# A guard on the q and k norms moves from ScalarE to GpSimd, and every engine's order of work is laid anew

**Profile.** How to read it: one execution, slowest core, us unless ns; L and a number is a source line. 1 busy time by engine, 2 the same in 40 slices (tenths; PEclk the granted TensorE clock), 3 DMA queues, 4 the chain that set the end, 5 groups by cost and what they waited for, 6 DMA issues and landing times.

```text
span 172.7 us, 4332 instructions; the slowest of 8 cores (171.9 to 172.9 us)
## 1 busy us (share of the span) xinstructions
PE 160.7 (93%) x1532; PEld 141.3 (82%) x1532; DVE 120.7 (70%) x408; ACT 111.5 (65%) x291; POOL 69.5 (40%) x76
## 2 busy tenths in 40 slices
PE   6999988798899999989989999999998899999993
PEld 6988888576668989978947779878977798999992
DVE  4623939789989647557999966465586747988273
ACT  2120266178999999906899999896248377725630
POOL 0300199318998993831399944240131010010000
PEclk9999999999999999999999999999999999999999
DMA  6899999305020010000014000400000000001000
GB/s 137 216 301 316 313 337 325 147 0 123 21 46 0 4 31 4 4 4 0 0 25 104 0 0 4 96 0 4 2 0 0 6 0 0 0 4 32 0 0 30
DMA packets 3814, 11.38 MB, mean 66 GB/s; under 512 B 465, under 2 KB 1746, under 8 KB 3410
## 3 DMA queue, kind: packets, MB, share of 16 engines
q1 hardware_dynamic: 3376, 10.79, 21.8%
q10 hardware_dynamic: 418, 0.33, 0.8%
HBM read 8.99 MB, written 0.26 MB: 54 GB/s over the span
## 4 chain that ended last, share of the span: by engine, by line
PE 59%; DVE 13%; DMA 10%; ACT 9%; issue 3%; POOL 2%; SPq 1%; DVEq 0%; ACTq 0%
DMA pack_attn<-in_attn 10%; PE ps L792 9%; PE ps L687 4%; PE ps L672 4%; PE ps L648 4%; PE ps L501 4%; PE ps L498 4%; PE ps L658 4%; PE ps L499 4%; PE ps L626 3%; PE ps L724 3%; ACT spectra L913 3%; PE ps L633 2%; PE ps L494 2%; PE ps L680 2%
## 5 line engine op out<-in xcount | busy, mean ns | idle before, releaser
L521 PE MATMUL ps<-still 128*128 128x256 f32 x144 | 24.7, 316 | 1.5 <-DVE qT L1007 1.5
L521 PEld LDWEIGHTS ps<-still 128*128 128x128 f32 x144 | 20.7, 212 | 1.6 <-DVE qT L1007 1.5
L1365 POOL TENSOR_TENSOR rs<-rs,neg_half 128x2 f32<-128x2 f32 x8 | 5.5, 694 | 35.2 <-DVE rs L1014 35.1
L991 ACT ACTIVATE pack_experts<-ps,pack_experts 128x256 f32<-128x256 f32 x32 | 12.6, 475 | 8.9 <-PE ps L501 6.7
L913 ACT ACTIVATE spectra<-ps,peak 128x128 f32<-128x128 f32 x64 | 18.2, 399 | 0.2
L792 PE MATMUL ps<-pack_experts 128*128 128x128 f32 x128 | 16.1, 276 | 0.0
L792 PEld LDWEIGHTS ps<-pack_experts 128*128 128x128 f32 x128 | 15.2, 192 | 0.7 <-issue 0.5
L1403 POOL TENSOR_TENSOR t<-t,ss 128x512 f32<-128x512 f32 x12 | 12.4, 1040 | 5.9 <-ACT ss L878 5.7
L1360 POOL TENSOR_TENSOR wqkv_lo<-pack_attn,wqkv_hi 128x512 fp32r<-128x512 f32 x6 | 7.6, 1275 | 15.1 <-ACT wqkv_hi L826 15.1
L1180 DVE TENSOR_REDUCE peak<-ps 128x4 f32<-128x512 f32 x16 | 10.6, 683 | 4.0 <-PE ps L648 4.0
L1146 DVE TENSOR_REDUCE ss<-sq 128x8 f32<-128x512 f32 x16 | 10.7, 677 | 0.7 <-ACT sq L863 0.6
(11 more groups left out here) (216 smaller groups left out, 472.1 us busy)
## 6 DMA issues: line engine op xcount, KB each, us to landing
pack_experts<-in_experts SPq DMA_DIRECT2D x1, 2120.0 KB, 26.8
vskew<-arena SPq DMA_DIRECT2D x14, 130.0 KB, 2.3
pack_attn<-in_attn SPq DMA_DIRECT2D x1, 1280.0 KB, 17.2
pack_ffn<-in_ffn SPq DMA_DIRECT2D x2, 601.0 KB, 19.4
pack_attn<-in_attn SPq DMA_DIRECT2D x1, 1152.0 KB, 19.8
pack_filters<-in_filters SPq DMA_DIRECT2D x1, 768.0 KB, 7.6
pack_dft<-in_dft SPq DMA_DIRECT2D x1, 704.0 KB, 9.8
pack_rope<-in_rope SPq DMA_DIRECT2D x1, 640.0 KB, 12.0
```

The source lines that it names most:

```text
L521: last = mm(o[:, 0:CP], still[:, 0:P], still[:, 0:CP], start=True, stop=True)
L991: activation(eh[ring("exA", key, 4)][:, c, :], bank(stage, key, "h")[:, c * CP:(c + 1) * CP], ACT.Relu, bias=w["e_b1"][:, e, c:c + 1]).the ...
```

**Timings so far.**

- time, median of 3 runs: 174.85 us (174.31 to 175.94)
- span of the profiled execution, slowest core: 172.9 us (cores: 171.9 to 172.9)
- TensorE matmul busy: 160.7 us, 93%
- VectorE busy: 120.7 us, 70%
- ScalarE busy: 111.5 us, 65%
- GpSimd busy: 69.5 us, 40%
- chain that ended last, share by engine: TensorE 59%, VectorE 13%, DMA 10%, ScalarE 9%

**Task.**

```python
def l2norm(t):
    return t / jnp.clip(jnp.linalg.norm(t, axis=-1, keepdims=True), 1e-12)
...
qkv = h @ wqkv
q, k, v = jnp.split(qkv, 3, axis=-1)
...
q = l2norm(q) * qs
k = l2norm(k) * ksc
q, k = rotary_xpos(q, k)
o = local_attention(q, k, v)
o = o.transpose(0, 2, 1, 3).reshape(b, n, INNER)
x = x + o @ wo
```

**Change tried.** Before, ScalarE made the inverse norm in three activations: Relu(s - 1e-24), Ln(. + 1e-24), Exp(-0.5 .), that is max(s, 1e-24) to the power -1/2. After, it makes two: Ln(s + 1e-34) and Exp(-0.5 .), and GpSimd takes the minimum of the result and 1e12, into a row of `ss` of its own, before it multiplies. The orders of all four engines and the banks of TensorE are new; the number of fillers stays 72. The diff is cut: of the order tables the new lines of TensorE, ScalarE and GpSimd are shown (the old ones stand above, with the kernel).

```diff
 FRAME = 2 * WIN
 MASKED = -1e30
+LEAST_LOG, MOST_NORM = 1e-34, 1e12
...
 PROGRAM = {
     "tensor": """
...
+        warm.0 warm.5 warm.4 warm.2 warm.6 warm.0 warm.7 warm.2 warm.7 hyT.73 hyG.1 hyV.67 spec.2 cvA.6 warm.3
+        warm.5 cvB.70 hyG.6 warm.2 warm.7 spec.3 cvA.4 warm.0 warm.5 warm.3 warm.7 cvB.05 warm.7 warm.0 warm.2
+        warm.4 warm.4 warm.4 warm.0 warm.7 hyO.6 warm.4 warm.4 warm.1 warm.0 warm.5 warm.7 warm.4 warm.2 warm.3
+        warm.1 xT.1 warm.2 warm.6 warm.7 warm.5 qkv.4 qkv.3 xT.2 qkv.6 warm.5 qkv.0 qkv.5 warm.1 warm.4 qkv.7
+        qkv.1 qkt.4 qkv.6 qkv.2 qkt.4 sim.70 qkt.4 qkv.5 warm.1 qkv.3 pt.7 qkt.2 pt.1 sim.04 av.17 qkt.6 qkv.5
+        pt.2 qkt.0 pt.4 ot.7 sim.16 av.30 qkt.5 wo.2 qkt.1 ot.5 sim.02 wo.4 pt.3 pt.5 sh.6 pt.2 av.14 pt.0 ot.4
+        av.52 fT.6 wo.3 ot.1 w1.4 w1.2 w1.3 wo.4 warm.5 warm.2 sh.1 w2.3 warm.4 xT.4 warm.2 warm.5 warm.7 warm.0
+        fT.7 qkv.6 qkv.4 w1.2 w1.7 w1.5 qkv.6 qkv.2 w2.7 qkv.4 xT.0 qkt.7 qkv.6 qkt.1 qkv.5 sim.20 qkt.4 qkv.1
+        qkv.7 qkv.3 qkt.5 pt.6 sim.27 pt.6 qkt.4 qkv.0 pt.1 pt.7 qkt.5 av.31 av.45 ot.3 sim.20 ot.3 wo.1 wo.3
+        qkt.4 pt.5 sh.3 qkt.2 qkv.4 pt.6 sim.71 fT.0 av.25 warm.4 w1.6 pt.4 pt.1 w1.0 w1.7 ot.5 av.64 w2.1
+        warm.2 ot.0 warm.6 wo.7 warm.0 wo.4 zT.0 sh.3 warm.2 l1p.56 sc.27 warm.0 warm.5 warm.1 warm.4 warm.4
+        fT.0 warm.5 warm.1 warm.6 warm.4 warm.7 warm.7 warm.1 w1.6 w1.1 w1.3 zT.6 warm.0 w2.2 exA.0 exA.6 exA.7
+        exA.4 gate.0 zT.3 exA.2 l1p.17 exB.0 sc.31 exB.6 gT.5 exB.4 gb.5 exA.2 exB.7 exA.3 exA.5 exB.1 exB.2
+        zT.0 exB.3 exB.5 exA.7 exA.0 gate.1 exB.3 exA.2 exA.4 exB.5 exB.0 gT.7 exA.4 gb.2 exA.7 exB.4 exA.3
+        exB.6 exA.2 exB.1 exB.5 exB.2 warm.3 warm.3 warm.2 warm.7
     """,
     "scalar": """
...
+        hyT sd spec cvB split split spec split masks cvB xT split sq sq vc rn sq xT rn sq rn vc qkt sq vc qkt sq
+        rn ex qkt ex sq rn qkt pt pt sq split rn ex ex split qkt pt rn qkt vc ot pt rn split ex split qkt ex qkt
+        split split ot ex ex pt pt pt split pt split ot fT w1 ot w1 w1 xT fT sq sq w1 split w1 w1 rn sq rn vc xT
+        sq rn qkt vc qkt sq rn split rn sq ex vc qkt ex qkt sq pt rn ex ex sq pt pt qkt pt qkt ot rn rn ot ex
+        qkt ex pt qkt vc pt fT ex ex w1 pt pt w1 w1 ot split ot zT l1p sc fT w1 w1 w1 zT exA exA exA exA zT l1p
+        gate gT exA sc exA exA exA zT exA exA exA gate exA gT exA exA exA exA
     """,
     "vector": """
...
     "gpsimd": """
...
+        lnA lnA split rope0 split split lnA lnA split rsum kr rsum kr rsum kr rsum kr rsum kr rsum kr rsum kr
+        rsum kr split sh split split fl sh split split split rsum fl rsum kr kr rsum kr rsum kr rsum kr rsum kr
+        rsum split rsum kr kr split sh fl lnA split sh split fl lnA split lnA lnA
     """,
 }
...
+        "hyT_sb": ("hyT", 2), "spec_sb": ("spec", 2), "sd_sums": ("sd", 1), "cvZ_sb": ("cvB", 1), "xT_sb": ("xT", 1), "log_sb": ("rn", 1), "rnorm": ("rn", 1), "mask_sb": ("masks", 1),
...
+    "gpsimd": {"w_lo": ("split", 1), "ln_rs": ("lnA", 1), "roped": ("rsum", 1), "capped": ("kr", 1), "kr": ("kr", 1), "edge": ("sh", 1), "y_b2": ("fl", 1),
...
-        least = sb("least", [P, 2])
+        least = sb("least", [P, 1])
...
                     act.wait_ge(sem["ss"], n_of("ss", key))
                     if key == KEYS_OF["rn"][0]:
                         act.wait_ge(setup_pool, 1)
-                    activation(norms, ss[:, ring("sim", (l, t), 4), 0, n * HEADS:(n + 1) * HEADS], ACT.Relu,
+                    activation(norms, ss[:, ring("sim", (l, t), 4), 0, n * HEADS:(n + 1) * HEADS], ACT.Ln,
                                bias=least[:, 0:1]).then_inc(sem["log_sb"], 1)
-                    act.wait_ge(sem["log_sb"], n_of("log_sb", key, 1))
-                    activation(norms, norms, ACT.Ln, bias=least[:, 1:2]).then_inc(sem["log_sb"], 1)
                     act.wait_ge(sem["log_sb"], n_of("log_sb", key))
                     activation(norms, norms, ACT.Exp, scale=-0.5).then_inc(sem["rnorm"], 1)
...
             g_ = nc.gpsimd
-            g_.memset(least[:, 0:1], -1e-24)
-            g_.memset(least[:, 1:2], 1e-24)
+            g_.memset(least[:, 0:1], LEAST_LOG)
             g_.memset(neg_half[:, :], -0.5).then_inc(setup_pool, 1)
             pool.wait_ge(setup_pool, 1)
 
...
                     l, t, n = key
                     g4, of_heads = ring("sim", (l, t), 4), slice(n * HEADS, (n + 1) * HEADS)
                     pool.wait_ge(sem["rnorm"], n_of("rnorm", key))
+                    g_.tensor_scalar(ss[:, g4, 1, of_heads], ss[:, g4, 2, of_heads], MOST_NORM, None, ALU.min).then_inc(
+                        sem["capped"], 1)
                     pool.wait_ge(sem["roped"], n_of("roped", key))
+                    pool.wait_ge(sem["capped"], n_of("capped", key))
                     g_.tensor_tensor(t1[g4][:, n, :, :], t1[g4][:, n, :, :],
-                                     ss[:, g4, 2, of_heads].unsqueeze(2).to_broadcast([P, HEADS, DH]), ALU.mult).then_inc(sem["kr"], 1)
+                                     ss[:, g4, 1, of_heads].unsqueeze(2).to_broadcast([P, HEADS, DH]), ALU.mult).then_inc(sem["kr"], 1)
```

More of the change, by code:

```diff
@@ L172 @@
+        fT.0 warm.5 warm.1 warm.6 warm.4 warm.7 warm.7 warm.1 w1.6 w1.1 w1.3 zT.6 warm.0 w2.2 exA.0 exA.6 exA.7
+        exA.4 gate.0 zT.3 exA.2 l1p.17 exB.0 sc.31 exB.6 gT.5 exB.4 gb.5 exA.2 exB.7 exA.3 exA.5 exB.1 exB.2
+        zT.0 exB.3 exB.5 exA.7 exA.0 gate.1 exB.3 exA.2 exA.4 exB.5 exB.0 gT.7 exA.4 gb.2 exA.7 exB.4 exA.3
+        exB.6 exA.2 exB.1 exB.5 exB.2 warm.3 warm.3 warm.2 warm.7
     """,
     "scalar": """
-        hyT sd spec cvB split masks split split spec split split cvB split split split split split split xT sq sq xT rn
@@ L180 @@
     """,
     "vector": """
[L182 to L185, removed]
@@ L186 @@
-        l1p fl sc av1 fT lnA w1 lnB w1 w1 add2 zT w2 lnA lnB zT gate sc gb l1p exB av1 exB lnA exB exB lnB exB zT exB
-        exB exB gate gb exB exB exB exB exB exB exB exB
+        lnA lnA lnB lnB bf sd cvB cvC cvI cvB cvC xadd lnA xadd lnB lnA xT lnB rope ssq rope ssq xT ssq rope
+        rope ssq rope mx mx ssq rope ssq rope mx mx nrm ssq nrm ssq rope mx nrm nrm mx wo mx mx wo sh nrm nrm fl
+        nrm nrm fT wo w1 w1 wo w1 sh w2 fl xT fT rope w1 rope w1 w1 ssq ssq w2 ssq rope xT rope ssq ssq mx rope
@@ L188 @@
+        mx ssq rope mx mx rope rope nrm nrm nrm nrm ssq ssq mx wo mx wo sh fl mx mx fT nrm nrm w1 w1 w1 add2 nrm
+        nrm w2 lnA wo lnB wo zT sh l1p fl sc av1 fT lnA w1 lnB w1 w1 zT add2 w2 lnA lnB zT gate sc l1p gb exB
+        av1 lnA exB lnB exB exB exB zT exB exB exB gate gb exB exB exB exB exB exB exB exB
     """,
     "gpsimd": """
-        lnA lnA split split split rope0 split split split lnA lnA rsum kr rsum kr rsum rsum kr kr rsum rsum kr kr split
-        rsum rsum kr kr split split split split split sh split split fl sh fl rsum kr rsum rsum kr kr rsum kr rsum rsum
@@ L192 @@
-        kr kr rsum rsum kr kr sh fl split lnA sh fl lnA lnA lnA
+        lnA lnA split rope0 split split lnA lnA split rsum kr rsum kr rsum kr rsum kr rsum kr rsum kr rsum kr
+        rsum kr split sh split split fl sh split split split rsum fl rsum kr kr rsum kr rsum kr rsum kr rsum kr
+        rsum split rsum kr kr split sh fl lnA split sh split fl lnA split lnA lnA
     """,
@@ L220 @@
     "scalar": {
-        "hyT_sb": ("hyT", 2), "spec_sb": ("spec", 2), "sd_sums": ("sd", 1), "cvZ_sb": ("cvB", 1), "xT_sb": ("xT", 1), "log_sb": ("rn", 2), "rnorm": ("rn", 1), "mask_sb": ("masks", 1),
+        "hyT_sb": ("hyT", 2), "spec_sb": ("spec", 2), "sd_sums": ("sd", 1), "cvZ_sb": ("cvB", 1), "xT_sb": ("xT", 1), "log_sb": ("rn", 1), "rnorm": ("rn", 1), "mask_sb": ("masks", 1),
         "sq_sb": ("sq", 1), "v_sb": ("vc", 1), "qkT_sb": ("qkt", 1), "exp": ("ex", 1), "pt_sb": ("pt", 1),
@@ L238 @@
     },
-    "gpsimd": {"w_lo": ("split", 1), "ln_rs": ("lnA", 1), "roped": ("rsum", 1), "kr": ("kr", 1), "edge": ("sh", 1), "y_b2": ("fl", 1),
+    "gpsimd": {"w_lo": ("split", 1), "ln_rs": ("lnA", 1), "roped": ("rsum", 1), "capped": ("kr", 1), "kr": ("kr", 1), "edge": ("sh", 1), "y_b2": ("fl", 1),
                "ff_rs": ("sh", 1)},
```

**Estimate beforehand.** No single engine was taken to bound the attention, with TensorE and ScalarE both nearly full. A gain taken as 2.0 us from fewer fillers gave 174.85 - 2.0 = 172.85, rounded to 172.8 us, range 170.3 to 175.8 us.

**Effect.** The edit cost 7.7% of the run time.

The changed kernel takes 189.19 us (188.19 to 190.03) where the kernel before takes 175.02 us: a ratio of 1.0775, with a 95% interval of 1.0697 to 1.0853. It is 14 us slower; 2 us faster had been forecast.

A forecast was written before the change was run, and what follows sets the result against it.

The forecast's parts named there:

- What bounds the stretch of the attention: Both layers' attention: no single engine rules; TensorE and ScalarE are busy nearly throughout, and GpSimd stands between them.
- The minimum's cost: GpSimd, before its 1.04 us multiplications: 0.1 to 0.5 us per minimum, so the way to kr stays about as long.
- the 0.34 us that ScalarE is spared on the same way: On the way to each norm: one activation fewer shortens it by about 0.34 us, start to start.
- The 4.9 us taken from ScalarE: In 16 norms: one activation fewer each, 16 x 0.306 us, which counts only where TensorE has something to drop.
- Fewer fillers in the first attention give 1.5 to 2.9 us: First layer, first scores to first fT: six fewer fillers give up to 2.9 us, about half if run back to back.
- The start and the experts' tail as they were: The start until the transforms' load lands and the experts' tail: left as they are, with no gain or loss counted.
- The way to the other side: Before some eight transposes: GpSimd's minimum and waits cost 0.7 us each, adding 8 x 0.4 us; near 176.3 us, no separate chance.

**Why the prediction was wrong.**

The change made the kernel 14 us slower, 189.2 us against 175.0, and most of it is lost by the new orders of work: with the guard alone changed, and the old orders, the kernel took 177.14 us against 174.50. In the traces the slowest core's span grew by 15.2 us (172.9 to 188.1). 8.8 us of that lie in the body, from layer 0's first transposed x on ScalarE (unit `xT`) to VectorE's last operation: 137.2 us before, 146.0 to 146.1 us on all eight cores of the changed kernel. The rest is the start (projections from 38.3 us on, in place of 34.3) and the tail. The parts, each from a run or a trace, are:

| part | us | from |
|---|---|---|
| TensorE at half clock from 6.5 to 17.7 us | 5.2 | first projection at 38.3 us on the slowest core, 33.1 us on the one with the full clock |
| GpSimd's weight splits holding back VectorE's scalar operations | 4.0 | body 146.0 to 142.0 us with only ten of GpSimd's splits moved to where it waited |
| the new guard, with the old orders | 2.6 | body 137.2 to 139.8 us with the guard alone changed |
| an instruction fetch among the output's last packets | 2 | output's issue to end 4.5 us, and 2.3 us without the trailing fillers |
| ScalarE's splits moved into layer 0's attention | 1.1 | body 146.0 to 144.8 us with eight moved back |
| the rest of the orders and banks | 1 | what is left of the 6.2 us from 139.8 to 146.0 |
| convolution, at the full clock | -1 | first projection at 33.1 us against 34.3 us before (33.4 to 34.3 by core) |

(A weight split makes the high and low part of a weight, the high one on ScalarE and the low one on GpSimd.) The two kinds of splits were moved in separate runs, not together, so that their sum is a reckoning. The largest single part in the slowest core's span is the clock at the start; with four fillers more at the front, and nothing else changed, the median fell from 188.45 to 185.36 us, so in the time it is worth some 3 us. The largest that the orders lose in the body of the kernel is the collision of GpSimd with VectorE.

Point by point:

- **What bounds the stretch of the attention.** The prediction took TensorE and ScalarE as the limit (12.74 of 13 us busy both) and GpSimd as a station between them. That was the wrong reading of a row that it had in hand: GpSimd was busy for 12.13 us of those 13 too. With the guard alone changed, the chain of waits runs through GpSimd without a break for 12 us of layer 1, and in layer 0's attention TensorE's busy time fell from 12.74 to 11.69 us of 13 although ScalarE had been relieved.
- **The minimum's cost.** It was put at 0.1 to 0.5 us, and the norm's way was said to stay as long. The size was right (0.24 us, 0.39 us to the start of the next operation), the use of it was wrong: it was set against the 0.34 us that ScalarE is spared on the same way, as a delay. On an engine with no idle time the 0.39 us is added for each minimum, five of them (5 x 0.39 = 1.95 us) in those 12 us alone, whatever ScalarE does. The 4.9 us taken from ScalarE are real (its busy time fell by 3.8 us in the changed kernel) and bought nothing there with the old orders.
- **Fewer fillers in the first attention give 1.5 to 2.9 us.** This step failed, and it carried the whole forecast gain. With six fewer, TensorE was busy for 11.35 of 13 us in layer 0's attention on the core with the full clock, where it had been 12.74, and the body got longer and not shorter: the time became idle time. No run took the fillers out alone, so what they would give by themselves stays open.
- **The start and the experts' tail as they were.** The prediction took both as untouched and put them at nothing. Both were changed, and the diff shows it: 9 fillers ahead of the first transposes in place of 11, none between them and the next unit in place of 4, four behind the last expert in place of none. Counting fillers only where they were thought to be in the way left out what they do at the start. With 18 filler matmuls ahead of the transposes and none behind, one core of eight had the full clock early and kept it (four of eight in the profiled execution of the kernel without the trailing fillers, which starts the same way); with 22 and 4, and nothing else of the start changed, all eight had it in the profiled execution, though single cores still lost some of it in others. The idle time before the transposes is no account of it: 0.45 to 1.23 us in the changed kernel, and up to 1.44 us in the kernel before on a core that kept the full clock. So the four fillers are shown as the cause of the lost clock, and what about them decides is not. The trailing fillers were taken to be free because nothing waits for them. Nothing does, but with them one more fetch of 16 KB of instructions comes (13 packets in place of 12), and on six cores it fell among the output's writes: the last 17 packets of the output started only as it ended. On the two cores where it came over 3 us before the output was issued, issue to end took 2.3 us, as without these fillers.
- **What was not looked at.** The prediction never asked where the weight splits went. ScalarE makes 3 of 15 ahead of the first xT where it made 11, and GpSimd's go to the ends of the layers, beside VectorE's normalizations. The Trainium skill, "SBUF — State Buffer", section "Who interferes with whom", says that VectorE's scalar operations can enter a mode in which they use a port pair that they share with GpSimd, that whichever issues first keeps it for the whole instruction, and that the other waits. The trace agrees for the splits: an operation on SBUF started 0.07 us behind a split takes 1.26 us and ends with it, the same operation takes 0.30 us alone, and one that reads PSUM takes 0.33 us beside a split. It does not for every GpSimd operation: at 5.5 us two of VectorE's scalar operations on 128x128 took 0.60 us together, as elsewhere, though the second began 0.19 us behind GpSimd's step of the norm on 128x2, which runs for 0.69 us; there the measurement decides.
- **The way to the other side.** The prediction's rival was that the minimum and its waits stand on the path, 8 x 0.4 = 3.2 us, and 176.3 us in the end (its own terms, 174.85 - 2.0 + 3.2, give 176.05). With the old orders that did happen, at 2.6 us. It missed by 13 us because it was the only one, and with the new orders it was not even a loss.

Guard and orders can't be added without care: with the old orders the new guard costs 2.6 us, with the new orders it saves 2.7 us (a body of 148.7 us with the old guard, 146.0 with the new). The new orders fill ScalarE (12.75 of 13 us in layer 0's attention with the old guard) and leave GpSimd room (8.54 us); with the old orders and the new guard ScalarE is busy for 11.47 us and GpSimd for 12.26. Counted from the old orders, as in the table, the guard is 2.6 us of the loss and the orders 6.2 in the body; counted the other way, the orders lose 11.5 us in the body and the guard gives 2.7 back. Left open: the last 1 us of the orders' loss, why the fetch of instructions came early on two cores, and whether the tail's 2 us show in the time, where 188.45 us without the trailing fillers and 189.19 us with them don't tell. Not tried: the old orders with fewer fillers.

**What to carry to other kernels.**

Where work moves between engines, look for the engine that the next wait belongs to, and count the moved operation as occupation of that engine, from its start to the start of the next; a relieved engine gives time only if it was the one waited for. Where an order of work is laid anew, compare all that moved against what runs beside it on the other engines, GpSimd against VectorE's scalar operations above all: moving ten GpSimd operations to where it was idle gave 4.0 us. Count the fillers at the start too, where four of them made 3 us of the time, and work behind the last result, which is not free if its instructions have to be fetched while the output is written.

**What the hardware showed.**

- VectorE's TENSOR_SCALAR on SBUF (0.30 us for 128x64) took up to 1.27 us beside a GpSimd subtraction of 128x512 (1.29 us) that had started 0.07 us before it; the same from PSUM stayed at 0.33 us beside one. Behind GpSimd's operation on 128x2 (0.69 us) one of 128x128 was not held back (0.34 us).
- Cores running one program had TensorE's full clock for good from 6.6 us on in one case and only from 15 to 18 us on in the seven others, five of which had it at 4.5 to 6 us and lost it again. That was with 18 filler matmuls ahead of the first transposes and none behind; with 22 and 4, or 22 and 8, the profiled cores with a record had it by 7.4 us and kept it. Idle time before the transposes (0.45 to 1.23 us, and 0 to 1.44 us) does not tell them apart.
- One 16 KB instruction fetch (0.96 to 1.66 us) stood ahead of the last 17 packets of the output on six cores, and the kernel ended some 2 us later there than on the two where it came early.
- A GpSimd minimum of 128x8 runs for 0.24 us and occupies the engine for 0.39 us.
